# Five column bands of 64 places for a sparse matrix, one shared list for every two row tiles, and rows moved between bands

## The diff under test

The wide band goes; there are five bands of 64 places with other column limits, so every chunk of layer two serves two tiles: 5 x 40 chunks where there were 79 + 4 x 40. The first band's half list is kept until the second tile of a pair, and one value gather, one row gather and one scatter table (`scatter_shared`) serve both. If a band of a tile has more than 64 entries, the rows past the 64th place are moved on: their entries of that band go to the next list (`ranks` on TensorE counts, `move_rows` on VectorE adds to the band ends). The offsets come behind the ranks and the move, and two more products give each band's total, from which `valid` is made. Chunks taken in one early iteration are either of the even or of the odd bands.

```diff
-    ENDS = (28, 40, 53, 65, NT)
+    ENDS = (18, 32, 49, 63, NT)
     NBD = len(ENDS)
-    WIDE = NBD - 1
+    FIRST = NBD - 1
     LAST_TILE = tuple(e - 1 for e in reversed(ENDS))
     THR = tuple(e * P for e in reversed(ENDS[:-1])) + (0,)
-    CAP = (HALFP,) * WIDE + (P,)
     NP = (NT + 1) // 2
...
     def half(b, t):
 
-        if b == WIDE:
-            return slice(0, P)
         return slice(0, HALFP) if b % 2 == t % 2 else slice(HALFP, P)
+
+    def closes(t):
+
+        return t % 2 == 1 or t == NT - 1
...
+        return [t for t in (2 * unit[1], 2 * unit[1] + 1) if t < NT]
+
+    def known_at(unit):
+
+        b, last = unit[0], tiles_of(unit)[-1]
+        return last if b == FIRST else merges[merge_of[last]][1] - 1
+
+    units = [(b, k) for b in range(NBD) for k in range(NP)]
...
+        options = []
+        for e in range(2):
+            ready = [u for u in units if u not in order and u[0] > 0 and u[0] % 2 == e
+                     and LAST_TILE[u[0]] <= i - 8 and known_at(u) <= i - 8]
+            mates = collections.Counter(u[1] for u in ready)
+            ready.sort(key=lambda u: (-mates[u[1]], u[1], -u[0]))
+            now = []
+            for u in ready:
+                tiles_now = sorted({t for v in now + [u] for t in tiles_of(v)})
+                if len(now) < EARLY and len(tiles_now) <= 2 * LSLOTS:
+                    now.append(u)
+            options.append(sorted(now, key=lambda u: (u[1], u[0])))
+        now = max(options, key=len)
         tiles_now = sorted({t for u in now for t in tiles_of(u)})
...
                 r = t % RING
+                n, k = (3 if closes(t) else 2), t // 2
                 pool.wait_ge(s_val, max(t - (RING - 1), 0))
                 pool.wait_ge(s_idx, t + 1)
-                pool.tensor_tensor(vix[r][:, :], rel[r][:, :], tile_base[r][:, :], ALU.add).then_inc(s_vix, 1)
+                pool.tensor_tensor(vix[r][:, 0:n], rel[r][:, 0:n], tile_base[r][:, 0:n], ALU.add).then_inc(s_vix, 1)
                 pool.wait_ge(s_vix, 2 * t + 1)
                 pool.wait_ge(s_agg, max(t - (RING - 1), 0))
-                pool.tensor_tensor(tile_base[r][:, :], tile_base[r][:, :], ring_step[:, :],
+                on = CH if t else 2
+                pool.tensor_tensor(tile_base[r][:, 0:on], tile_base[r][:, 0:on], ring_step[:, 0:on],
                                    ALU.add).then_inc(s_vix, 1)
-                for q in range(CH):
+                if n == 3:
+
+                    pool.wait_ge(s_valp, max(k - 1, 0))
+                    pool.indirect_dma_start(vraw_p[k % 2][:, :], None, adj_flat,
+                                            bass.IndirectOffsetOnAxis(ap=vix[r][:, 2:3], axis=0)
+                                            ).then_inc(s_vgp[k % 2], 16)
+                    pool.wait_ge(s_agg, max(2 * k - 2, 0))
+                    pool.indirect_dma_start(Gp[k % 2][:, 0:D], None, item,
+                                            bass.IndirectOffsetOnAxis(ap=jall[:, t * CH + 2:t * CH + 3], axis=0),
+                                            bounds_check=N - 1, oob_is_err=False).then_inc(s_Gp[k % 2], 16)
+                for q in range(2):
                     pool.indirect_dma_start(vraw[r][:, q:q + 1], None, adj_flat,
                                             bass.IndirectOffsetOnAxis(ap=vix[r][:, q:q + 1], axis=0)
...
+            def ranks(t):
+
+                pe.wait_ge(s_codes, t + 1)
+                pe.wait_ge(s_idx, t)
+                nc.tensor.matmul(psUpto, upto[:, :], cs_all[:, t, 2:NS], start=True, stop=False)
+                nc.tensor.matmul(psUpto, nupto[:, :], cs_all[:, t, 1:NBD], start=False, stop=True).then_inc(s_rank, 1)
+
             def offsets(t):
 
-                pe.wait_ge(s_codes, t + 1)
+
+                pe.wait_ge(s_move, t + 1)
                 pe.wait_ge(s_idx, t)
                 starts, ends = cs_all[:, t, 0:NBD], cs_all[:, t, 1:NS]
                 nc.tensor.matmul(psS[:, 0:NBD], before[:, :], ends, start=True, stop=False)
                 nc.tensor.matmul(psS[:, 0:NBD], nbefore[:, :], starts, start=False, stop=True)
+                nc.tensor.matmul(psTot, ones_m[:, :], ends, start=True, stop=False)
+                nc.tensor.matmul(psTot, nones_m[:, :], starts, start=False, stop=True)
...
             def aggregate(t):
-                r = t % RING
+                r, k, h = t % RING, t // 2, half(FIRST, t)
                 pe.wait_ge(s_M, t + 1)
-                pe.wait_ge(s_G[r], 16 * CH * (t // RING + 1))
+                pe.wait_ge(s_G[r], 16 * 2 * (t // RING + 1))
                 pe.wait_ge(s_aggv, t)
-                for q in range(CH):
-                    last = nc.tensor.matmul(psG, M[t % 2][:, q, :], G[r][:, q, :],
-                                            start=(q == 0), stop=(q == CH - 1))
-                last.then_inc(s_agg, 1)
+                for q in range(2):
+                    nc.tensor.matmul(psG, M[t % 2][:, q, :], G[r][:, q, :], start=(q == 0), stop=False)
+                pe.wait_ge(s_Mp, k + 1)
+                pe.wait_ge(s_Gp[k % 2], 16 * (k // 2 + 1))
+                nc.tensor.matmul(psG, Mp[k % 2][h, :], Gp[k % 2][h, :], start=False, stop=True).then_inc(s_agg, 1)
...
+                    ranks(i - 1)
                     offsets(i - 1)
...
+            def move_rows(t):
+
+
+                dve.wait_ge(s_rank, t + 1)
+                link(nc.vector.tensor_tensor(in_band[:, :], cs_all[:, t, 2:NS], cs_all[:, t, 1:NBD], ALU.subtract))
+                link(nc.vector.scalar_tensor_tensor(out=moved[:, :], in0=psUpto, scalar=float(HALFP), in1=in_band[:, :],
+                                                    op0=ALU.is_gt, op1=ALU.mult))
+                nc.vector.tensor_tensor(cs_all[:, t, 1:NBD], cs_all[:, t, 1:NBD], moved[:, :], ALU.add).then_inc(s_move, 1)
+
             def row_steps(t):
                 dve.wait_ge(s_small, t + 1)
                 dve.wait_ge(s_fld, t)
@@ -1126,11 +1166,10 @@
                 link(nc.vector.tensor_copy(f[:, 1:NFH], psS[:, NBD:]))
                 nc.vector.tensor_tensor(f[:, NFH:NF], psS[:, 2 * NBD:], f[:, 1 + NBD:NFH], ALU.subtract)
                 for b in range(2):
-                    nc.vector.tensor_tensor(steps_m[:, 0:2, half(b, t)],
-                                            iota_e[:, 0:HALFP].unsqueeze(1).to_broadcast([P, 2, HALFP]),
-                                            psS[:, b:WIDE:2].unsqueeze(2).to_broadcast([P, 2, HALFP]), ALU.is_ge)
-                nc.vector.tensor_tensor(steps_m[:, 2, :], iota_e[:, :], psS[:, WIDE:NBD].to_broadcast([P, P]),
-                                        ALU.is_ge).then_inc(s_steps, 1)
+                    last = nc.vector.tensor_tensor(steps_m[:, 0:3 - b, half(b, t)],
+                                                   iota_e[:, 0:HALFP].unsqueeze(1).to_broadcast([P, 3 - b, HALFP]),
+                                                   psS[:, b:NBD:2].unsqueeze(2).to_broadcast([P, 3 - b, HALFP]), ALU.is_ge)
+                last.then_inc(s_steps, 1)
...
+                    n = 3 - b
+                    nc.vector.tensor_tensor(valid[r][h, 0:n], entry_no[h, 0:n], psTot[h, b:NBD:2], ALU.is_lt)
+                    link(nc.vector.tensor_tensor(slot[h, 0:n], entry_no[h, 0:n],
+                                                 psF[h, 1 + b:2 + b + (n - 1) * (NF + 2):NF + 2], ALU.subtract))
...
-                link(nc.vector.tensor_tensor(valid[r][:, :], code[:, :], band_floor[t % 2][:, :], ALU.is_gt))
...
+                if t % 2:
+
+                    h, of = half(FIRST, t - 1), (t - 1) * CH + 2
+                    nc.vector.tensor_copy(jall[h, t * CH + 2:t * CH + 3], jall[h, of:of + 1])
+                    nc.vector.tensor_copy(rall[h, t * CH + 2:t * CH + 3], rall[h, of:of + 1])
+                    nc.vector.tensor_copy(valid[r][h, 2:3], valid[(t - 1) % RING][h, 2:3])
+                    nc.vector.tensor_copy(rel[r][h, 2:3], rel[(t - 1) % RING][h, 2:3]).then_inc(s_idx, 1)
+                else:
+                    h = half(FIRST, t)
+                    nc.vector.tensor_scalar(rel[r][h, 2:3], rel[r][h, 2:3], float(P * N), None,
+                                            ALU.add).then_inc(s_idx, 1)
...
             def scatter(t):
-                r, at = t % RING, slice(t * CH, (t + 1) * CH)
-                dve.wait_ge(s_vg[r], 16 * CH * (t // RING + 1))
+                r, at = t % RING, slice(t * CH, t * CH + 2)
+                dve.wait_ge(s_vg[r], 16 * 2 * (t // RING + 1))
                 dve.wait_ge(s_idx, t + 1)
-                nc.vector.tensor_tensor(vall[:, at], vraw[r][:, :], valid[r][:, :], ALU.mult).then_inc(s_val, 1)
+                nc.vector.tensor_tensor(vall[:, at], vraw[r][:, :], valid[r][:, 0:2], ALU.mult).then_inc(s_val, 1)
                 dve.wait_ge(s_val, t + 1)
                 dve.wait_ge(s_agg, max(t - 1, 0))
-                for q in range(CH):
+                for q in range(2):
                     c = t * CH + q
```

(121 more changed lines are left out.)

## What the kernel has to compute

```python
def gnn0(user_feat, item_feat, adj, W_item, b_item, W_user, b_user):
    h = item_feat @ W_item.T + b_item
    b = user_feat @ W_user.T + b_user
    return relu(adj @ h + b)

def gnn1(H, A, W):
    d = sum(A, axis=1) ** -0.5
    return relu((d[:, None] * A * d[None, :]) @ H @ W)

x = layernorm(x + gnn0(x, item_feat, adj, W_item, b_item, W_user, b_user))   # x: 10000 x 128
x = layernorm(x + gnn1(x, adj, W1))
```

## The kernel as it stood

| | |
|---|---|
| median of three | 1315.95 us (1312.88 to 1316.54) |
| profiled execution | 1312.53 us, span 1310.9 us |
| TensorE busy | 904.3 us (69%) |
| VectorE busy | 1035.4 us (79%) |
| ScalarE busy | 891.5 us (68%) |
| GpSimd busy | 742.8 us (57%) |
| DMA queue of the stream (q1) | 410.46 MB, 78.5% of the 16 engines' span |
| DMA queue of the gathers (q0) | 22816 packets, 20.92 MB, 5.6% |

### One profiled run, no edit

The page is one execution under the profiler, slowest core; times in us unless marked ns, Lnnn a source line. Parts: engine busy times, 40 slices in busy tenths (PEclk is TensorE's granted clock), DMA queues, the critical chain, the costliest instruction groups (busy, mean ns, idle before and its releaser), DMA issues. The chain is left out here.

```text
span 1310.9 us, 20968 instructions
## 1 busy us (share of the span) xinstructions
PE 904.3 (69%) x4587; PEld 528.9 (40%) x4587; DVE 1035.4 (79%) x5383; ACT 891.5 (68%) x1288; POOL 742.8 (57%) x912
## 2 busy tenths in 40 slices
PE   3667766677766666767667767767876787858653
PEld 1234444333333333444434434434444444435442
DVE  3587787887877777888888888988899798764796
ACT  5777787877877777667887678777777777411144
POOL 1335435445354445775566757576675677566774
PEclk9688788877778898787988889887889888565555
DMA  9999999999999999999999999999999997101143
GB/s 381 405 409 408 366 400 405 391 403 409 408 386 402 395 392 391 357 367 398 403 403 388 401 379 388 397 402 405 376 397 395 394 369 225 27 20 34 41 112 88
DMA packets 111476, 443.03 MB, mean 338 GB/s; under 512 B 23664, under 2 KB 64164, under 8 KB 71348
## 3 DMA queue, kind: packets, MB, share of 16 engines
q1 hardware_dynamic: 66004, 410.46, 78.5%
q0 software_dynamic: 22816, 20.92, 5.6%
q10 hardware_dynamic: 22528, 10.25, 2.8%
HBM read 441.75 MB, written 10.24 MB: 345 GB/s over the span
## 5 line engine op out<-in xcount | busy, mean ns | idle before, releaser
L946 ACT ACTIVATE signs<-arena 128x2500 bf16<-128x2500 f32 (+1 forms) x316 | 721.2, 2283 | 67.9 <-DMA arena<-in_adj_dram 55.8
L710 PE MATMUL bank<-signs,pow 128*128 128x500 bf16 (+1 forms) x1580 | 490.1, 451 | 318.5 <-ACT signs L946 316.3
L710 PEld LDWEIGHTS bank<-signs,pow 128*128 128x128 bf16 (+1 forms) x1580 | 155.4, 111 | 530.7 <-ACT signs L946 373.2
L646 POOL DMA_INDIRECT G<-in_L_gnn_item_feat_dram,jall x237 | 237.5, 1002 | 72.2 <-issue 71.9
L642 POOL DMA_INDIRECT vraw<-in_adj_dram,vix x237 | 228.0, 962 | 68.7 <-issue 64.5
L636 POOL TENSOR_TENSOR vix<-rel,tile_base 128x3 uint32<-128x3 uint32 x79 | 15.3, 194 | 290.7 <-DVE vall L1202 252.8
L612 POOL DMA_INDIRECT Gy<-y_scratch,jpair x145 | 146.2, 1008 | 47.3 <-issue 41.4
L1015 ACT ACTIVATE sq<-agg 128x2 f32<-128x2 f32 x79 | 16.0, 202 | 193.0 <-DVE agg L1226 192.7
L612 POOL DMA_INDIRECT Gy<-y_scratch,jall x78 | 78.1, 1002 | 61.1 <-PE bank L797 31.8
L797 PE MATMUL bank<-Gy,My 64*128 64x128 f32 (+1 forms) x576 | 82.8, 333 | 17.4 <-DMA Gy<-y_scratch,jpair 11.5
L738 PEld LDWEIGHTS bank<-G,M 128*128 128x128 f32 x474 | 83.4, 238 | 17.5 <-issue 7.9
(11 more groups left out here) (179 smaller groups left out, 1824.1 us busy)
## 6 DMA issues: line engine op xcount, KB each, us to landing
arena<-in_adj_dram SPq DMA_DIRECT2D x312, 1250.0 KB, 16.3
own<-in_L_gnn_item_feat_dram ACTq DMA_DIRECT2D x78, 64.0 KB
y_scratch<-arena ACTq DMA_DIRECT2D x78, 64.0 KB, 8.1
arena<-in_x_dram SPq DMA_DIRECT2D x9, 512.0 KB, 16.2
out_dram<-arena SPq DMA_DIRECT2D x18, 256.0 KB, 2.4
vraw<-in_adj_dram,vix POOLq DMA_INDIRECT x237
G<-in_L_gnn_item_feat_dram,jall POOLq DMA_INDIRECT x237
Gy<-y_scratch,jpair POOLq DMA_INDIRECT x145, 4.7
```

The costliest lines, as they stand in the source:

```text
L646: pool.indirect_dma_start(G[r][:, q, 0:D], None, item, bass.IndirectOffsetOnAxis(ap=jall[:, t * CH + q:t * CH + q + 1], axis=0), bounds_ch ...
L710: last = nc.tensor.matmul(psM[t % 2][:, 0:CW], pow2[0:n, blk, :], src[0:n, j * CW:(j + 1) * CW], start=(blk == 0), stop=(blk == NB - 1))
L946: nc.scalar.activation(signs[k % SIGN_RING][0:n, :], piece[k % ADJ_RING][0:n, :], ACT.Sign, accum_out=sgn_all[0:n, t, p:p + 1]).then_inc(s ...
```

## Forecast, written ahead of the run

The prediction took the DMA engines to bound the matrix stream until about 1,085 us. Its terms, -3 (fewer transfers) - 6.5 (fewer gathers) + 3 (longer loop) = -6.5 us against 1316, gave 1309 us, range 1293 to 1329.

## On the chip

Change in run time: +9.5%.

The changed kernel takes 1440.08 us against 1314.41 us measured beside it: a ratio of 1.0951, 95% interval 1.0916 to 1.0985. It is slower by a tenth.

A forecast was written before the change was run, and what follows sets the result against it.

The forecast's parts named there:

- The stream is set by the DMA engines, VectorE is next with 1.7 us of room an iteration: Until about 1,085 us: DMA share 1.00 at 392 GB/s limits the stream; VectorE works some 12.0 of 13.7 us an iteration.
- The wait for the ranks comes earlier in the iteration but draws on the same room: VectorE in the stream: the new wait uses the idle time where it already waited 17.6 us for offsets over 26 iterations.
- About 0.4 us more work for VectorE per iteration, which its room holds: VectorE in the stream: row moves and column copies, less saved tables, add about 0.4 us net, within 1.7 us of room.
- The DMA engines gain about 3 us from fewer tiny transfers: In the stream: fewer gathers per pair of tiles may give the DMA engines about 3 us in all.
- Behind the stream five gathers fewer and a longer loop, 3.5 us less: After the stream: five fewer gathers of y at 1.30 us save 6.5 us, against some 3 us for a longer loop.
- The longer loop: In the last tiles, behind the stream: the loop between VectorE and TensorE gets longer, costing some 3 us.
- On the other side, 40 iterations longer by 0.4 us, 1,328 us: Iterations with eight additions already fill VectorE; ranks' wait and extra operations lengthen 40 by 0.4 us: about 1,328 us; slower 0.29.

## Looking back

### Why the prediction was wrong

**The main cause.** The forecast was 1309 us (1293 to 1329); the kernel takes 1440.08 us. It is 9.5% slower because the new wait of VectorE for the ranks closes a loop through the programs of three engines: last sign of a tile (ScalarE), last fold, early sums and ranks (TensorE), move, scatter, diagonal and residual (VectorE), square root and then the first sign of the next tile (ScalarE). From one square root to the next it took 16.27 us in the mean, where it had taken 14.29 us; ScalarE's wait at the square root rose from 192.7 to 404.9 us, and the DMA share from 700 to 900 us fell from 1.00 to 0.89. The loop was opened and closed on the chip. With the ranks and the move left out the kernel took 1305.22 us. With the same work, but scatter, diagonal and residual ahead of the move, it took 1316.85 us, the time of the kernel before (a stream 31.1 us longer and an end 24.5 us shorter, in the profiled executions). With nothing changed but a wait for the offsets put into the old kernel at that place it took 1452.38 us. With only ScalarE's root put an iteration later it took 1332.07 us.

**"The stream is set by the DMA engines, VectorE is next with 1.7 us of room an iteration": right of the kernel before, and of no use for the change.** Busy time tells what an engine can hold, not when. After the change TensorE, VectorE, ScalarE and GpSimd are all busy for less of the stretch from 700 to 900 us than before (VectorE 148.6 us for 175.1).

**"The wait for the ranks comes earlier in the iteration but draws on the same room": the step that failed.** The prediction weighed the wait against VectorE's idle time, as if it were work. What counted was what stands behind it in VectorE's order. In the kernel before, VectorE waited for the offsets at the head of the next iteration, behind the residual, so ScalarE had its input by then. The new wait stands ahead of the residual, and ScalarE takes the square root of its result ahead of the next signs. The ranks, in turn, run on TensorE behind the fold of the last signs, and that by their place in the program, not by their data: in one turn of the trace the codes they count were written at 722.57 us and the entries they also wait for were done at 724.37 us, and they ran at 726.71 us. Whether an earlier place for them on TensorE would open the loop too was not tried. VectorE waited 275.0 us for the ranks, 3.5 us for each of 79 tiles, and the old wait at the row steps shrank from 64.4 to 1.1 us. The Trainium skill, "PSUM — Partial Sum Buffer", section "Engine vs sequencer instructions", says that the queues of ScalarE, VectorE and GpSimd are strict FIFO. The trace agrees: at 724.37 us VectorE had its entries done and stood 2.58 us, and the scatter, which needs nothing of the ranks, began only behind the move, at 727.42 us.

**"About 0.4 us more work for VectorE per iteration, which its room holds": the size was too high, and the step holds.** VectorE's busy time rose from 1035.4 to 1046.3 us, 0.14 us for each of 79 tiles. With all the added work but the ranks and the move the kernel took 1305.22 us.

**"The DMA engines gain about 3 us from fewer tiny transfers": not seen.** The 3 us were worked out from no row. With the ranks and the move left out, the last pass over signs began at 1141.0 us, 12.2 us later than in the kernel before. What takes these 12 us was not tried.

**"Behind the stream five gathers fewer and a longer loop, 3.5 us less": right in direction, much too small.** From the last sign to the end the time fell from 182.1 to 159.1 us, and to 156.9 us without the ranks and the move. The longer loop, put at 3 us, is then some 2 us here. The term that was mis-sized is the number of chunks. The schedule gives 17 fewer gathers in that part, not five, and so does the trace (95 before, 78 after); at the 1.30 us between two gathers that is, as an estimate, 22.1 us, about what was measured. That the gathers alone set this part was not tried. Chunks of two tiles each, 200 for 239, leave 46 for the end where 56 were left.

**"On the other side, 40 iterations longer by 0.4 us, 1,328 us": the right wait, for another reason, at a tenth of the price.** It was thought to cost where additions already fill VectorE. But VectorE had more idle time after the change, not less, and the stream grew by 160.2 us, 2.0 us for each of 79 tiles, where 16 us had been set.

### What to carry to other kernels

Before a wait goes into the program of an engine, list what stands behind it in that program and who waits for that; if one of these leads back to what the wait is for, it is a loop, and its turn (here 16.27 us in the mean), not any engine's busy share, can be the time of an iteration. Here the wait was cheap behind the last result that another engine waited for: moving it there with its three operations brought the kernel from 1440.08 to 1316.85 us. Where all engines and the DMA share fall together, as here, look for a pair of waits that grew in step.

### What the runs showed of the hardware that was not expected

TensorE's granted clock changes within a turn. In the changed kernel it stood 3.87 us for the first sign of the next tile, and the group of five folds after that ran at a granted clock of 0.50 (1.2 GHz), 2.27 us, while the last group of the same tile ran at 1.00 (2.4 GHz), 1.22 us. Stretches of the changed kernel, with TensorE's busy time, granted clock, DMA share and GB/s:

```profile
715.24:717.20 1.96, 1.96 (x5) 0.50 0.90 363
...
724.70:725.80 1.10, 1.10 (x7) 1.00 0.99 407
```

The kernel before has such groups too: after 3.95 us without work, five folds took 2.27 us there, at 712.45 us. Over the whole execution the mean of a fold's product rose from 451 to 486 ns, and the clock from 700 to 900 us fell from 0.86 to 0.79. That the loop is the reason is not shown: with only ScalarE's root an iteration later, TensorE stood 75.2 us for signs in all, for 339.5 us in the change, and the clock of that stretch was 0.75. In the turn above ScalarE's signs show no wait for the slow groups, and the last group, which the ranks follow, ran at the full clock; so the lower clock was not seen to lengthen the loop here.
